# Attention and a top-1 expert layer on eight cores: two program forms per expert, another set of pre-cast weight chunks, and loads moved to SyncE

**Profiler page.** How to read it: one execution, slowest core, us unless ns; L and a number is a source line. 1 busy time by engine, 2 the same in 40 slices (tenths; PEclk the granted TensorE clock), 3 DMA queues, 4 the chain that set the end, 5 groups by cost and what they waited for, 6 DMA issues and landing times.

```text
span 1550.7 us, 23370 instructions; the slowest of 8 cores (1532.9 to 1550.7 us)
## 1 busy us (share of the span) xinstructions
PE 1326.8 (86%) x7504; PEld 681.6 (44%) x7504; DVE 620.1 (40%) x1179; ACT 661.0 (43%) x1034; POOL 260.4 (17%) x583
## 2 busy tenths in 40 slices
PE   4799898998999888677752599999999999999995
PEld 1334444444444443223321455555464646455552
DVE  6245777777777778216642102011020303030211
ACT  1123777877777777853421221314040403131220
POOL 4103333333242331100111001001000101000100
PEclk9899999999999999989985699999999999999998
DMA  9939999999999999615397699999999999999950
GB/s 152 137 46 132 122 106 112 111 117 111 117 114 111 110 121 186 133 35 129 93 146 97 182 165 172 226 327 239 169 209 297 285 169 186 272 309 167 172 109 21
DMA packets 31337, 240.92 MB, mean 155 GB/s; under 512 B 4712, under 2 KB 4840, under 8 KB 16112
## 3 DMA queue, kind: packets, MB, share of 16 engines
q0 software_dynamic: 20688, 163.66, 70.6%
q1 hardware_dynamic: 5616, 57.31, 12.1%
q10 hardware_dynamic: 4912, 18.40, 4.5%
HBM read 365.17 MB, written 75.55 MB: 284 GB/s over the span
## 4 chain that ended last, share of the span: by engine, by line
PE 37%; DVE 4%; another core or an unknown queue 4%; DMA 4%; issue 3%; ACT 2%; DVEq 0%; ACTq 0%; POOL 0%; POOLq 0%
PE ps_all L829 19%; PE ps_all L812 13%; PE ps_all L780 3%; DMA arena<-x 2%; DVE arena L1040 1%; DMA xs<-arena 1%; DMA arena<-xs 1%; DVE arena L950 1%; PE ps_all L745 1%; DVE arena L951 1%; PE ps_all L822 1%; DVE arena L995 1%; PE ps_all L777 1%; ACT arena L907 0%
## 5 line engine op out<-in xcount | busy, mean ns | idle before, releaser
L581 DVE TENSOR_REDUCE arena<-ps_all 128x1 f32<-128x512 f32 (+1 forms) x512 | 334.9, 672 | 136.4 <-PE ps_all L418 98.7
L829 PE MATMUL ps_all<-arena 128*128 128x512 bf16 x1536 | 336.3, 382 | 0.0
L560 ACT ACTIVATE arena<-ps_all 128x1024 bf16<-128x1024 f32 x320 | 278.1, 892 | 107.6 <-PE ps_all L443 105.3
L921 ACT ACTIVATE arena<-ps_all,arena 128x320 bf16<-128x320 f32 x256 | 133.9, 527 | 438.0 <-PE ps_all L812 433.9
L812 PE MATMUL ps_all<-arena 128*128 128x320 bf16 x2048 | 284.9, 300 | 14.1 <-ACT arena L921 13.0
L812 PEld LDWEIGHTS ps_all<-arena 128*128 128x128 bf16 x2048 | 199.7, 98 | 99.1 <-issue 20.3
L418 PE MATMUL ps_all<-arena 128*128 128x512 bf16 (+3 forms) x640 | 209.8, 347 | 31.1 <-DVE arena L581 28.4
L829 PEld LDWEIGHTS ps_all<-arena 128*128 128x128 bf16 x1536 | 150.4, 98 | 185.4 <-issue 8.1
L443 PE MATMUL ps_all<-arena 128*128 128x512 bf16 (+3 forms) x640 | 173.0, 353 | 17.4 <-ACT arena L560 17.4
L393 PE MATMUL ps_all<-arena 128*128 128x512 bf16 x512 | 138.2, 384 | 38.4 <-DMA arena<-xt 21.1
L459 PE MATMUL ps_all<-arena 128*128 128x512 bf16 (+3 forms) x640 | 152.8, 355 | 0.2
(11 more groups left out here) (124 smaller groups left out, 1013.0 us busy)
## 6 DMA issues: line engine op xcount, KB each, us to landing
arena<-w POOLq DMA_DIRECT2D x40, 2048.0 KB, 28.1
wcb<-w POOLq DMA_DIRECT2D x48, 1024.0 KB, 37.1
arena<-wcb SPq DMA_DIRECT2D x24, 2048.0 KB, 24.6
arena<-xs ACTq DMA_DIRECT2D x8, 1028.0 KB, 18.1
arena<-x ACTq DMA_DIRECT2D x11, 512.0 KB, 9.4
xs<-arena SPq DMA_DIRECT2D x8, 514.0 KB, 20.0
arena<-xs ACTq DMA_DIRECT2D x8, 514.0 KB, 25.8
arena<-wqk POOLq DMA_DIRECT2D x8, 512.0 KB, 34.3
```

Source lines behind the costliest of these rows:

```text
L560: a.activation(PT[s % NPT][:, 0:w], ps_st[s % 2][:, 0:w], AF.Exp, bias=0.0, scale=1.0).then_inc(s_ex, 1)
L581: v.reduce_max(MX[gg % 2][:, j, 1 - h, p:p + 1], ps_s[n % 2][:, 0:w], AX.X).then_inc(s_sr, 1)
L829: ii = t.matmul(ps_y[q][:, half * 512:(half + 1) * 512], hT[:, fc, o:o + 128], ring8(n)[:, fc % 8, half * 512:(half + 1) * 512], start=Fal ...
L921: a.activation(hT[:, fc, :], work_f32(w)[:, 0:CAP], AF.Relu, bias=b1s[:, e, fc:fc + 1], scale=1.0).then_inc(s_wev, 1)
```

**Starting point.**

- time, median of 3: 1551.31 us (1550.52 to 1551.45)
- the profiled execution: 1552.25 us, span of its slowest core 1550.7 us
- spans of the eight cores: 1532.9 to 1550.7 us
- PE / DVE / ACT / POOL busy: 1326.8 / 620.1 / 661.0 / 260.4 us
- mean granted TensorE clock, core 5: 0.959
- HBM read / written: 365.17 / 75.55 MB
- q0 (GpSimd's DMA): 163.66 MB, 70.6% of 16 engines' span

**Task.**

```python
# a layer of attention, then a layer of experts; both with residual and layer norm
q, k, v = (einsum('bsd,hda->bhsa', x, W) + b for each of three)      # 16 heads of 64
z = softmax(causal(q @ k.T / 8)) @ v
x = layernorm(x + einsum('bsha,had->bsd', z, Wo) + bo)
probs = softmax(x @ w_router)                  # 8 experts, the largest one is taken
sel, wgt = argmax(probs), max(probs)
for e in range(8):                             # w1[e] 1024x4096, w2[e] 4096x1024
    y = relu(x @ w1[e] + b1[e]) @ w2[e] + b2[e]
    out += where(sel == e, wgt, 0) * y
x = layernorm(x + out)
```

**Change tried.** TensorE loads the eight token counts into registers, and for each expert branches to one of two forms of its program: with three tiles and 320 columns, or, at 256 tokens or fewer, with two tiles and 256 columns. The other engines run the same program in both cases; the semaphore that tells of the third tile is raised together with that of the second. The third tile now reads 64 rows, and its other 64 are cleared once. Thirty chunks are cast in DRAM, 7, 8 and every second one from 9 on, 9 halves before attention, 45 in it, 6 in the router stage. Wv comes in two halves, behind the first and the second piece of x, and V items stand between the first projections. SyncE issues the loads of x tiles 5 to 15 and of token rows; 13 arena places serve the x tiles.

```diff
-PRE = (2, 4, 6)
-NCV, CVW = len(PRE) * 16, 4
+PRE = [7, 8] + list(range(9, 64, 2))
+NCV, CVW = len(PRE) * 2, 8
...
+    x1t = [V(o, F32, XW) for o in [late, 180352] + [65536 + 4112 * i for i in range(3)]
+           + [114688 + 4112 * i for i in range(4)] + [163904 + 4112 * i for i in range(4)]
+           + [late, 180352, 114688]]
+    X_AFTER = {13: 0, 14: 1, 15: 5}
...
-    ITEMS = ([("p", n) for n in range(8)] + [("v", n) for n in range(32)]
-             + [("p", n) for n in range(8, 16)])
+    V_ORDER = ([(tk, 0) for tk in range(8)] + [(tk, 1) for tk in range(8)]
+               + [(tk, half) for tk in range(8, 16) for half in range(2)])
+    ITEMS = [("p", 0), ("p", 1)] + [("v", n) for n in range(4)]
+    ITEMS += [("p", 2), ("p", 3)] + [("v", n) for n in range(4, 16)]
+    ITEMS += [("p", 4), ("p", 5)] + [("v", n) for n in range(16, 24)]
+    ITEMS += [("p", 6), ("p", 7)] + [("v", n) for n in range(24, 32)]
+    ITEMS += [("p", n) for n in range(8, 16)]
...
+    def cast_weights(gp, i, behind):
+
+        n, half = PRE[i // 2], i % 2
+        if i >= behind:
+            gp.wait_ge(s_cv[(i - behind) % CVW], 16 * ((i - behind) // CVW + 1))
+        gp.dma_start(wcb_h[i // 2, :, half * 4096:(half + 1) * 4096],
+                     w_h[n // 8, n % 8, :, half * 4096:(half + 1) * 4096]).then_inc(
+                         s_cv[i % CVW], 16)
...
                 if tg == 0:
+                    gp.dma_start(bv_row, bv_h[:, :]).then_inc(s_bvl, 16)
+                if tg < 2:
+                    gp.dma_start(Wv[tg].rearrange("p a b -> p (a b)"), wv_h[tg]).then_inc(
+                        s_wvl[tg], 16)
...
-                if u in (3, 9, 15, 20, 25, 30, 35) and ncv < NCV:
-                    cast_weights(ncv)
+                if u in ((3, 9, 15, 20, 25, 30, 35) if c < 6 else (14, 22, 30) if c == 7 else ()):
+                    cast_weights(gp, ncv, 4)
...
             last_row = gp.to_reg(S - 1)
+            load_w(3)
...
-            gp.wait_ge(s_x[6], 16)
-            load_w(3)
             for k in range(NTC):
...
-                if k == 8:
+                if k < 6:
+                    cast_weights(gp, NCV - 6 + k, 8)
+                if k == 9:
                     for b in range(2, 5):
                         gp.wait_ge(s_sc[b], 16)
                     load_w(1)
+
+            gp.wait_ge(s_xr[0], 32)
             load_w(6)
...
         @blk.sync
         def _(s):
+            def rows_in(e):
+                xr = XRb[e % 3]
+                s.dma_start(xr[:, 0:2, :], xs_h[e * S:e * S + 256, :].rearrange(
+                    "(t p) d -> p t d", p=128)).then_inc(s_xr[e % 3], 16)
+                s.dma_start(xr[64:128, 2, :], xs_h[e * S + 256:e * S + CAP, :]).then_inc(
+                    s_xr[e % 3], 16)
+
+            for k in range(5, 13):
+                s.dma_start(x1t[k][:, 0:1024], x_t[k]).then_inc(s_x[k], 16)
+            for k in range(13, 16):
+                s.wait_ge(s_sc[X_AFTER[k]], 16)
+                s.dma_start(x1t[k][:, 0:1024], x_t[k]).then_inc(s_x[k], 16)
+            for k in range(NTC):
+                s.wait_ge(s_sc[k], 16)
+            for e in range(3):
+                rows_in(e)
...
-            t.wait_ge(s_cnt, 1)
+            t.wait_ge(s_cnt, 4)
+            n_e = [nc.values_load(cnti[0:1, e:e + 1], engines=[t.engine], min_val=0, max_val=S,
+                                  skip_runtime_bounds_check_because="a count of S tokens")
+                   for e in range(EX)]
...
-            def up(e):
+            def up(e, cols):
...
-                        ii = t.matmul(work_f32(w)[:, 0:CAP],
+                        ii = t.matmul(work_f32(w)[:, 0:cols],
                                       ring8(n)[:, dc, (fc % 8) * 128:(fc % 8 + 1) * 128],
-                                      XTe[:, dc, :], start=(dc == 0),
+                                      XTe[:, dc, 0:cols], start=(dc == 0),
...
-                    ii.then_inc(s_ymm, 1)
-                elif fc % 8 == 7 and q == 2:
+
+                    ii.then_inc(s_ymm, 2 if (q, tiles) == (1, 2) else 1)
+                elif fc % 8 == 7 and q == tiles - 1:
                     ii.then_inc(s_w2use, 1)
...
+            def expert(e, tiles):
+                up(e, 256 if tiles == 2 else CAP)
                 if e + 1 < EX:
                     tokens(e + 1)
-                for q in range(3):
+                for q in range(tiles):
                     bias2(e, q)
...
+            for e in range(EX):
+                with t.If(n_e[e] > 256):
+                    expert(e, 3)
+                with t.Else():
+                    expert(e, 2)
+            t.end_ifs()
...
+            v.wait_ge(s_sc[7], 16)
+            v.wait_ge(s_sc[8], 16)
+            for b in range(3):
+                v.memset(XRb[b][0:64, 2, :], 0.0).then_inc(s_third, 1)
```

More of the change, by code:

```diff
@@ L101, in build_nc @@
     wqk_h = nc.dram_tensor("wqk", [8, 128, 2048], F32, kind="ExternalInput")
-    wv_h = nc.dram_tensor("wv", [128, 8192], F32, kind="ExternalInput")
+    wv_h = nc.dram_tensor("wv", [2, 128, 4096], F32, kind="ExternalInput")
     wo_h = nc.dram_tensor("wo", [128, 8192], F32, kind="ExternalInput")
@@ L111, in build_nc @@
     out_h = nc.dram_tensor("out", [S, Dm], F32, kind="ExternalOutput")
-    wcb_h = nc.dram_tensor("wcb", [len(PRE), 8, 128, 8192], BF16, kind="Internal")
+    wcb_h = nc.dram_tensor("wcb", [len(PRE), 128, 8192], BF16, kind="Internal")
     xs_h = nc.dram_tensor("xs", [NSLOT, XW], F32, kind="Internal")
@@ L122, in V @@
         n = int(np.prod(dims)) * mybir.dt.size(dtype)
-        assert off % 64 == 0 and off + n <= AR_BYTES, (off, n)
+        assert off % 16 == 0 and off + n <= AR_BYTES, (off, n)
         ap = ar[:, off:off + n].bitcast(dtype)
@@ L132, in sem @@
         return nc.alloc_semaphore(name=name)
-    c_at = [194048]
+    c_at = [194176]
     def C(dtype, *dims):
@@ L149, in build_nc @@
     iota8i, iota8f, ridx_i, ridx = C(I32, 8), C(F32, 8), C(I32, 4), C(F32, 4)
-    cnt, cmaxf, cmaxi = C(F32, 8), C(F32, 1), C(I32, 1)
+    cnt, cmaxf, cmaxi, cnti = C(F32, 8), C(F32, 1), C(I32, 1), C(I32, 8)
     bnst, mv, rstd, nmb = C(F32, 2, 6), C(F32, 2), C(F32, 1), C(F32, 1)
@@ L169, in build_nc @@
     VV3 = V(81920, BF16, 8, 16, 3, 64)
[L170 to L180, removed]
-    Wo_bf = V(16384, BF16, 8, 1024)
[L186 to L189, removed]
+    ZT = V(131136, BF16, 8, 2048)
+    Wv = [V(131136 + 8192 * i, BF16, 8, 512) for i in range(2)]
+    zero_t = V(147520, F32, XW)
+    PT = [V(163904 + 2048 * i, BF16, 1024) for i in range(NPT)]
+    bv_row = V(163904, BF16, 1024)[0:1, :]
+    Wqk = [V(180352 + 4096 * i, BF16, 2, 8, 128) for i in range(2)]
+    madd = V(188544, BF16, 128)
+    rec = V(188800, F32, 512)
+    Wm = [V(190848 + 1024 * i, BF16, 4, 2, 64) for i in range(2)]
+    MX = [V(192896 + 128 * i, F32, 4, 2, 4) for i in range(2)]
+    one_zero = V(193152, BF16, 512)
+    Wo_bf = V(16384, BF16, 8, 1024)
+    x1t = [V(o, F32, XW) for o in [late, 180352] + [65536 + 4112 * i for i in range(3)]
+           + [114688 + 4112 * i for i in range(4)] + [163904 + 4112 * i for i in range(4)]
+           + [late, 180352, 114688]]
+    X_AFTER = {13: 0, 14: 1, 15: 5}
+    xb1, XT1 = V(184512, BF16, 2, 1024), V(188608, BF16, 2, 8, 128)
     wring = [V(o, BF16, 8192) for o in (0, 65536, 32768, 49152, 81920, 98304, 16384)]
@@ L218, in build_nc @@
     s_wl = [sem("wqk_loaded0"), sem("wqk_loaded1")]
-    s_wvl, s_wol = sem("wv_loaded"), sem("wo_loaded")
+    s_wvl, s_wol = [sem("wv_loaded0"), sem("wv_loaded1")], sem("wo_loaded")
     s_pj, s_pje, s_qk = sem("proj_mm"), sem("proj_evacuated"), sem("qk_ready")
@@ L232, in build_nc @@
     s_x = [sem(f"xres_loaded{i}") for i in range(NTC)]
-    ITEMS = ([("p", n) for n in range(8)] + [("v", n) for n in range(32)]
-             + [("p", n) for n in range(8, 16)])
-    ROWS0 = {14: 0, 22: 1, 34: 2}
-    NI = len(ITEMS)
+    V_ORDER = ([(tk, 0) for tk in range(8)] + [(tk, 1) for tk in range(8)]
[5 more added lines that the diff above has]
+    ITEMS += [("p", n) for n in range(8, 16)]
+    PIECE_AT = {}
+    for i in range(NP):
+        g = PIECES[i][0] // 4
+        lo, hi = ((5, 7), (11, 20), (25, 34), (35, 48))[g]
+        of_g = [k for k in range(NP) if PIECES[k][0] // 4 == g]
+        PIECE_AT.setdefault(lo + (hi - lo) * of_g.index(i) // len(of_g), []).append(i)
+    ROWS0 = {10: 0, 23: 1, 37: 2}
     def chunk_cols(n):
         return slice((n % 8) // 2 * 512, (n % 8) // 2 * 512 + 512)
+    def cast_weights(gp, i, behind):
[5 more added lines that the diff above has]
+                         s_cv[i % CVW], 16)
     with nc.Block() as blk:
@@ L246, in _ @@
         def _(gp):
[L247 to L253, removed]
             cleared, split = 0, 16
@@ L285, in _ @@
                 if tg == 0:
+                    gp.dma_start(bv_row, bv_h[:, :]).then_inc(s_bvl, 16)
+                if tg < 2:
+                    gp.dma_start(Wv[tg].rearrange("p a b -> p (a b)"), wv_h[tg]).then_inc(
```

(93 more changed lines are left out.)

**After the run.** The kernel now needs 1.4% more time.

The kernel took 1570.55 us (median of 4, 1564.71 to 1577.43) beside 1550.91 us for the kernel before: a ratio of 1.0137, 95% interval 1.0087 to 1.0186. It is slower, by about 20 us. The slowest core is now core 4, with a span of 1575.4 us in the profiled execution (1548.0 before, when core 5 was the slowest).

What follows compares the result with a forecast made beforehand. The prediction saw waits for data at the start, the x load and last scatter in the router stage, and TensorE's work in the expert stage. Gains 12 + 30 + 52 - 15 = 79 us gave 1472 us, range 1432 to 1515.

Steps and rivals of the forecast that it cites:

- the expert stage, which was to pay for most: Expert stage: two-tile forms for experts with at most 256 tokens, taken as 52 us on the slowest core.
- The x load should leave the chain: about 30 us: Router stage: thirteen arena places and early SyncE loads take the 28.55 us x tile load off the chain, about 30 us.
- the six casts cost nothing: Router stage: six half chunks cast there, so the last scatter, 17.31 us, stays in the chain; no cost entered the sum.
- The 28.55 us in the chain: Router stage: load of an x tile that waits for an arena place and shares the DMA with weight loads.
- 20.7 us for each expert: Expert stage: with two tiles, down loses 13.9 us and up at most some 6.8 us, for at most 256 tokens.
- the 2.5 assumed: Expert stage: number of two-tile experts taken for the slowest core, which sets the time; 52 us.
- Branches, colder code and imperfect overlap may take back 15 us.: Deduction from the summed gains for branches, colder code and imperfect overlap: 15 us.
- The full DMA as a limit: Expert stage: DMA full at 342 or 180 GB/s limits further gains; 30 and 27 chunks take 499 us, plus token rows.
- I take 12 of these 30.5 us to go.: Start: TensorE's waits for transposed x (21.1 us) and Wv (9.4 us) shrink by 12 us through reordered loads and V items.
- The prediction's strongest counter-case: Full DMA makes TensorE wait in every expert, casts delay the router stage, branches refill code: about 1560 us; slower 0.05.

**Why the prediction was wrong.**

The forecast was 1472 us, 79 us faster; the kernel became 1.4% slower, 1570.55 us. The main cause of the slower time is the placing of the casts in DRAM: three halves in the last head pair and six in the router stage. With them came 18.5 us between attention and the router stage and 27.8 us in the router stage (core 4), while the expert stage, which was to pay for most, gave only 16.0 us on that core. With the six casts of the router stage alone left out (their three chunks cast on the way into the arena instead), the time fell from 1.4% above before to 0.2% below. With as many chunks cast as before the change and none of them late, it was 0.8% below.

- **"The x load should leave the chain: about 30 us", and the six casts cost nothing.** This is the step that failed most. The router stage grew by 27.8 us instead of shrinking by 30. The prediction named the six casts but priced them at zero, beside a DMA that it had itself called shared with weight loads. Three x tiles still wait for an arena place, which comes free when a scatter lands, and a scatter now landed in a median of 48.3 us. So the last x load was issued 128 us after the first output projection, and VectorE waited 28.9 us for it (13.1 us for x tiles before, all on core 4). With the six casts left out, and SyncE's loads and the 13 places kept, the scatters' median on core 4 was 7.3 us, the last x load came after 77 us, and no engine waited for an x tile: the x load did leave the chain. The stage then took 162 to 175 us (196 to 217 with the casts). But that is worth far less than 30 us. In a run without any late cast the stage was 160.7 to 171.6 us, from 0.7 us longer to 15.8 us shorter than before, core by core. The 28.55 us in the chain are the duration of a transfer; what VectorE had waited for x tiles before was 2.1 to 16.2 us.
- **A term that was not in the sum: the end of the first block, 18.5 us.** After the change all engines stand still from 685 to 704 us. The second block starts 3 to 4 us after GpSimd's last DMA of the first block has landed, here a cast issued at 664.9 us. Moving the three casts one head pair earlier didn't help, since a weight load behind them then landed last, at 712.1 us, with the second block's start at 715.7 us. With no cast after pair 5 the wait was 3.1 to 3.2 us on every core.
- **"20.7 us for each expert" with two tiles.** The size was right: 37.3 us up became 30.6, and 41.55 us down became 27.73. The slowest core has four such experts, more than the 2.5 assumed: 82 us.
- **"Branches, colder code and imperfect overlap may take back 15 us."** No working was given for this term, and it was far too small: they took back nearly all. On the slowest core the gaps after jumps are 37.3 us, waits for weights 29.5 us, and slower matmuls after each gap part of the rest. With the branches added to the old kernel and both forms alike, so that nothing could be saved, it lost about 46 us, with no wait for weights. With every expert in one form of three tiles, the new kernel's expert stage on that core was 647.1 us, beside 642.7 us with the two forms: as the change stands, the two forms are worth about 4 us where the time is set, and 9 to 52 us on the other cores. The two profiles come from two chips, and 4 us is less than the spread of one kernel's times.
- **The full DMA as a limit.** This was seen, but taken for a floor far below. A shorter expert asks for its chunks sooner than some of them arrive. With the two forms added to the old kernel, whose casts come for a whole expert at a time, the waits for weights on core 4 were 45.2 us and the result 1.2% slower; with the alternating plan they were 29.5 us. The expert stage of core 4 was 686.3 us there, on another chip, and 642.7 us with the whole change, but most of that difference is not the plan's: waits for ScalarE were 28.7 us there and 0.8 us here. With 24 pre-cast chunks instead of 30, the waits for weights rose to 60 us.
- **"I take 12 of these 30.5 us to go."** The waits for x and Wv fell by 14.1 us, and 11.8 us of new waits for VectorE and GpSimd came in. Attention ended 2.7 us earlier on core 4, and between 4.4 us earlier and 5.5 us later on the others: the term is lost.

A gain of the change that the prediction didn't see: without any branch the expert stage had become 12 to 22 us shorter (640 to 647 against 657 to 662 us), about as much as TensorE's 14.5 us of waits for ScalarE's evictions on core 4, of which 0.8 us was left. The change had moved the layer norm's small steps to later evictions and the row loads to another engine; which of the two ended these waits wasn't tried. Of the 16.0 us that the expert stage of core 4 gave, some 12 us are this gain.

The prediction's strongest counter-case (late weights, casts that delay the router stage, a refill of code at each jump, 1560 us), to which it gave 0.05, is in the main what happened, with 29.5 us of late weights, 27.8 us in the router stage and 37.3 us of gaps on the slowest core. Weights were late in some experts only, on core 5 in none, and the wait at the end of the first block was not in it.

On the jumps: the Trainium skill, "Runtime: NRT & Kernel Launch", section "Instruction fetch mechanics", says that "a taken branch whose target isn't in the current 2-page window forces a DMA fetch of the target page before execution can continue". The traces agree as far as they go: with both forms alike, the instruction queue moved 46 pieces in the expert stage with branches and 31 without, and a single jump left a gap of 1.1 to 5.9 us; that the fetch takes all of this time wasn't tried. The Trainium skill, "Advanced Engine Details and Errata", section "Control Flow Timing", gives 51 ns for a branch and 108 ns with a compare. The gap measured here is some 10 to 55 times as long, so that this figure can't be used for a jump over a whole form.

**What to carry to other kernels.**

Price a transfer that is moved into a stage by what that stage's own small transfers then wait for, not by the room that the DMA seems to have; and look at what is still in flight at the end of a block, because the next one may wait for it. Price a transfer that leaves the chain by what an engine waits for it, not by its length in the chain. A shorter form behind a branch has to win more than its jumps cost, on the core with the most jumps and the fewest short forms, and only where data for the next step arrives as fast as the shorter form asks for it. Two forms in line make the order matter: one of the four transitions was free, one cost two jumps.

**What the runs showed of the hardware.**

- A jump of TensorE over a form of some 410 to 480 matmuls cost 1 to 6 us, mostly 3 to 6, at times with a second gap of up to 7 us soon after; two in a row cost 9 to 15 us, and falling through nothing. In one window after a double jump the first 40 up matmuls ran at a mean granted clock of 0.75 and took 7.43 instead of 5.45 us.
- The second block of the program began 3 to 4 us after the landing of GpSimd's last DMA of the first, though the output projection, with which it begins, needs neither the cast nor the weight chunk that landed. Whether the chip or the way the program ends a block makes it wait wasn't tried.
- An indirect scatter issued by GpSimd landed in a median of 48.3 us with six casts of 1 MB each in DRAM beside it on the same engine's queue, and in 7.3 us without (core 4; 39 to 51 and 7 to 17 us over the cores).
